# Query stage of a gated cross-attention block: other places for the normalisation, the weight remainders and the last stacks

**Profile.** The page is one execution under the profiler, slowest core; times in us unless marked ns, Lnnn a source line. Parts: engine busy times, 40 slices in busy tenths (PEclk is TensorE's granted clock), DMA queues, the critical chain, the costliest instruction groups (busy, mean ns, idle before and its releaser), DMA issues.

```text
span 2492.2 us, 48768 instructions
## 1 busy us (share of the span) xinstructions
PE 2390.7 (96%) x18361; PEld 1417.2 (57%) x18386; DVE 1435.4 (58%) x2522; ACT 1356.8 (54%) x2893; POOL 852.7 (34%) x857
## 2 busy tenths in 40 slices
PE   7997999999999999999999999858999999999999
PEld 5775466666666666666666666534555555544444
DVE  5664777777776777777777767634444444410000
ACT  4765688787787787877877877732111111110000
POOL 3563345555554645555646455410000000000000
PEclk9998999999999999999999999869999999999999
DMA  6684434343434343434444333334232333243451
GB/s 225 216 260 159 141 95 130 82 131 100 121 92 116 104 118 99 112 110 100 110 110 111 94 97 96 109 112 136 95 116 90 112 95 110 87 139 108 134 161 51
DMA packets 248971, 298.10 MB, mean 120 GB/s; under 512 B 110496, under 2 KB 205216, under 8 KB 248224
## 3 DMA queue, kind: packets, MB, share of 16 engines
q1 hardware_dynamic: 248736, 294.98, 40.8%
HBM read 196.22 MB, written 49.55 MB: 99 GB/s over the span
## 4 chain that ended last, share of the span: by engine, by line
PE 33%; POOL 31%; issue 31%; DMA 2%; DVE 1%; ACT 1%; POOLq 1%; SPq 0%; DVEq 0%; ACTq 0%
PE ps L1489 21%; POOL krs L664 13%; PE ps L1516 11%; POOL oinv L682 4%; POOL kms L659 3%; POOL qrs L625 3%; POOL osum L680 2%; POOL ca L694 2%; POOL osum L687 2%; POOL cn L708 1%; POOL oinv L684 1%; DMA stage<-x_normalised 1%; POOL qms L622 1%; POOLq L60 1%; ACT pf L897 0%
## 5 line engine op out<-in xcount | busy, mean ns | idle before, releaser
L1390 PE MATMUL ps<-wk,cpair 128*128 128x512 f16 x4608 | 1116.8, 379 | 8.2 <-DVE cpair L1104 6.9
L1217 DVE TENSOR_TENSOR plo<-pf,phi 125x448 f16<-125x448 f32 x768 | 504.7, 658 | 218.6 <-ACT phi L888 212.2
L1390 PEld LDWEIGHTS ps<-wk,cpair 128*128 128x128 f16 x4608 | 399.0, 97 | 382.4 <-issue 10.6
L897 ACT ACTIVATE pf<-ps 125x448 f32<-125x448 f32 x768 | 417.6, 544 | 244.7 <-PE ps L1408 232.0
L1489 PE MATMUL ps<-xnTh,w12q 128*128 128x512 f16 (+1 forms) x1408 | 480.1, 355 | 3.8 <-ACT xnTh L913 3.8
L1489 PE MATMUL ps<-xnTl,w12q 128*128 128x512 f16 (+1 forms) x1408 | 479.8, 354 | 0.0
L888 ACT ACTIVATE phi<-pf 125x448 f16<-125x448 f32 x768 | 444.3, 579 | 8.6
L664 POOL TENSOR_TENSOR krs<-kms,mhalf 125x8 f32<-125x8 f32 x192 | 328.6, 1712 | 15.1
L1408 PEld LDWEIGHTS ps<-qT,kst 128*125 128x125 f16 x1536 | 210.2, 139 | 149.8 <-DMA kst<-kpair 5.5
L1432 PE MATMUL ps<-val,phi 125*128 125x65 f16 x3072 | 281.9, 193 | 12.7 <-DVE plo L1217 12.2
L659 POOL TENSOR_TENSOR kms<-kss,keps 125x8 f32<-125x8 f32 x192 | 72.2, 376 | 623.5 <-DVE kss L1172 623.5
(11 more groups left out here) (112 smaller groups left out, 2667.0 us busy)
## 6 DMA issues: line engine op xcount, KB each, us to landing
gbuf<-in_wffn SPq DMA_DIRECT2D x66, 512.0 KB, 4.9
wraw<-in_wffn SPq DMA_DIRECT2D x66, 512.0 KB, 5.9
kst<-kpair SPq DMA_DIRECT2D x128, 250.0 KB, 4.6
cstream<-in_ctx SPq DMA_DIRECT2D x48, 500.0 KB, 4.4
craw<-in_ctx SPq DMA_DIRECT2D x48, 500.0 KB, 6.1
hid<-hidden SPq DMA_DIRECT2D x7, 2816.0 KB, 12.8
hidden<-hh SPq DMA_DIRECT2D x66, 256.0 KB, 2.1
kst<-kpair SPq DMA_DIRECT2D x128, 125.0 KB, 2.5
```

The source lines that it names most:

```text
L897: act.activation(pf[0:KW, e % 6, :], bank(3 + e % 3)[0:KW, 0:2 * S], ACT.Exp, bias=LN128, scale=SCALE).then_inc(p_ready, 1)
L1217: dve.tensor_tensor(plo[0:KW, e % 6, :, :], pf[0:KW, e % 6, :].rearrange("p (t n) -> p t n", t=2), phi[0:KW, e % 6, :, :], ALU.subtract).t ...
L1390: mm = pe.matmul(bank(pt)[:, :], cpair[:, n % RING, a, kc, :], wkp[g][:, w, kc, :], start=(kc == 0 and m == 0), stop=(kc == KC - 1 and m = ...
```

**Timings so far.**

| what | us |
|---|---|
| time, median of 3 (lowest, highest) | 2493.79 (2493.74, 2496.1) |
| the profiled execution: its time | 2493.99 |
| the profiled execution: its span | 2492.2 |
| TensorE busy | 2390.7 (96%) |
| VectorE busy | 1435.4 (58%) |
| ScalarE busy | 1356.8 (54%) |
| GpSimd busy | 852.7 (34%) |
| TensorE busy in 250 us to 275 us, of 25 | 24.68 |
| TensorE busy in 225 us to 250 us, of 25 | 13.92 |

**Task.**

```python
def _layernorm(x, axis=-1, eps=1e-05):
    m = jnp.mean(x, axis=axis, keepdims=True)
    v = jnp.var(x, axis=axis, keepdims=True)
    return (x - m) / jnp.sqrt(v + eps)

# x (8, 224, 1024), context (8, 750, 1024), 32 heads of 32, hidden 2816, all float32
def xattn(x, context, Wq, Wk, Wv):
    q = x @ Wq.T
    k_raw = context @ Wk.T
    v_raw = context @ Wv.T
    q = q.reshape(b, n, NHEADS, HEAD_DIM).transpose(0, 2, 1, 3)
    kv = jnp.concatenate([k_raw, v_raw], axis=-1).reshape(b, m, NHEADS, HEAD_DIM, 2)
    k, v = kv[..., 0].transpose(0, 2, 1, 3), kv[..., 1].transpose(0, 2, 1, 3)
    scores = jnp.einsum('bhnd,bhmd->bhnm', _rmsnorm(q), _rmsnorm(k)) * HEAD_DIM ** (-0.5)
    out = jnp.einsum('bhnm,bhmd->bhnd', jax.nn.softmax(scores, axis=-1), v)
    return out.transpose(0, 2, 1, 3).reshape(b, n, NHEADS * HEAD_DIM)

x = x + jnp.tanh(g_xattn[0]) * xattn(_layernorm(x), ctx, Wq, Wk, Wv)
x = x + jnp.tanh(g_ffn[0]) * bitlinear_ffn(_layernorm(x), w1, w2, w3)   # ternary weights
```

**Patch.** In a step of the query stage, VectorE takes the statistics of the x tile two steps ahead in the first half (it was the second), and scales it in the second half (it was after it); the remainder of a weight is made half a step after its high part. GpSimd's order follows. The first three context tiles are loaded at the start of the last step, and context tile 0 is split within it, before the last half is normalised. The wait for the whole stage before unit 0 is gone from TensorE, ScalarE, VectorE and GpSimd; the last two stacks of Q are transposed in unit 0 at r = 1 and 6 and copied out at r = 2 and 7. In units 0 and 1 the squares of a weight move from r = 2, 4 to r = 8, 10, and its split from one slice a slot at r = 14 to 21 to two at r = 18 to 21. The buffer wjunkb gets a place of its own.

```diff
-        W_B_SQUARES = {2: (0, 1), 4: (2, 3)}
-        W_B_SPLIT = {14 + n: n for n in range(KC)}
+        W_B_SQUARES = {8: (0, 1), 10: (2, 3)}
+        W_B_SPLIT = {18 + n: 2 * n for n in range(KC // 2)}
...
-        def phase_a_over(eng):
-
-            eng.wait_ge(qTa_ready, 2 * NT)
-            eng.wait_ge(qTb_ready, 2 * NT)
+        Q_TAIL = ((0, 1, 2), (1, 6, 7))
+
+        def q_tail(k, r, step):
+
+            if k:
+                return []
+            return [c for c, pe_step, out_step in Q_TAIL if r == (pe_step if step == "stack" else out_step)]
...
             def step_a(i, par, last):
+                if i == NT - 1:
+                    sp.wait_ge(xT_ready, NT)
+                    for n in range(3):
+                        load_ctx(n)
...
-            sp.wait_ge(xT_ready, NT)
-            for n in range(3):
-                load_ctx(n)
-            for c in range(2):
-                save_q(2 * NT - 2 + c, NT - 1, c)
+            load_ctx(3)
+            save_q(2 * NT - 2, NT - 1, 0)
+            load_ctx(4)
+            load_ctx(5)
+            save_q(2 * NT - 1, NT - 1, 1)
             for c in range(2):
                 sp.wait_ge(q_saved[c], 32 * NT)
...
                     if u == 0:
                         load_gates(0)
                         load_gates(1)
-                        for n in range(3, KT):
-                            load_ctx(n)
                         load_gates(2)
                         load_gates(3)
...
             def step_a(i, par, last):
                 q_rstd(2 * i)
-                q_rstd(2 * i + 1)
                 if not last:
                     x_rstd(i + 2, par)
+                q_rstd(2 * i + 1)
...
-                    if t == 3 and w_late(u):
+                    if t == 4 and w_late(u):
                         w_scale(w_late(u))
...
+                    if h == 2 * NT - 1:
+                        act.wait_ge(csc_ready, 1)
+                        ctx_high(0)
                     half_high(h, c)
...
-            for c in range(2):
-                half_out(2 * NT - 2 + c, NT - 1, c)
-
-
-            phase_a_over(act)
...
-            act.wait_ge(csc_ready, NC // CB)
-            ctx_high(0)
...
+                    for c in q_tail(k, r, "out"):
+                        half_out(2 * NT - 2 + c, NT - 1, c)
...
                         for n in splits(u, t):
+                            if r == 1:
+                                act.wait_ge(csc_ready, NC // CB)
                             ctx_high(n)
...
-                        w_high(w_late(u), range(W_B_SPLIT[r], W_B_SPLIT[r] + 1))
+                        w_high(w_late(u), range(W_B_SPLIT[r], W_B_SPLIT[r] + 2))
...
                     if c == 0 and (not last or last == NT - 2):
                         x_low(i + 1, 1 - par)
-                    if (i, c) in W_A_SPLIT:
-                        gw, kc = W_A_SPLIT[i, c]
+                    if c == 0 and not last:
+                        x_norm(i + 2, par)
+                    if c == 1 and not last:
+                        x_norm2(i + 2, par)
+                    late = (i, 0) if c else (i - 1, 1)
+                    if late in W_A_SPLIT:
+                        gw, kc = W_A_SPLIT[late]
                         w_low(gw, range(kc, kc + 2))
-                    if c == 1 and not last:
-                        x_norm(i + 2, par)
...
+                    if h == 2 * NT - 1:
+                        ctx_low(0)
                     half_norm(h, c)
-                if not last:
-                    x_norm2(i + 2, par)
...
             half_low(2 * NT - 1, 1)
-            for c in range(2):
-                half_out(2 * NT - 2 + c, NT - 1, c)
-
-
-            phase_a_over(dve)
             dve.memset(val[:, :, :, :, 2 * DH:VW], 1.0).then_inc(v3_ready, 1)
+            ctx_tables(NC // CB - 1)
+            dve.wait_ge(tanh_ready, 1)
+            dve.wait_ge(ctab_step, 5 * (NC // CB))
+            w_tables(0)
...
-            ctx_low(0)
...
+                    for c in q_tail(k, r, "out"):
+                        half_out(2 * NT - 2 + c, NT - 1, c)
...
-                    if w_late(u) and r == 10:
+                    if w_late(u) and r == 14:
                         w_norm(w_late(u), bank(2)[:, 256:256 + WQ])
...
-                        w_low(w_late(u), range(W_B_SPLIT[r], W_B_SPLIT[r] + 1))
+                        w_low(w_late(u), range(W_B_SPLIT[r], W_B_SPLIT[r] + 2))
...
             tiles_of_x(pe, step_a)
-            for c in range(2):
-                q_stack(2 * NT - 2 + c, c)
-
-
-            phase_a_over(pe)
...
+                    for c in q_tail(k, r, "stack"):
+                        q_stack(2 * NT - 2 + c, c)
...
-                        if w_late(u) and t == 2:
+                        if w_late(u) and t == 3:
                             w_sum(w_late(u), bank(2)[:, 256:256 + WQ])
-                        if w_late(u) and t == 3:
+                        if w_late(u) and t == 4:
                             pe.wait_ge(wfr_step, 2 * w_late(u) + 1)
```

More of the change, by code:

```diff
@@ L164, in flamingo_kernel @@
         craw = sb(pb, "craw", [P, 3, KC, KW], F32)
+        wjunkb = sb(pb, "wjunkb", [P, 2, 512], BF16)
         kst = sb(pb, "kst", [P, 2, HG, SK], F16)
@@ L167, in flamingo_kernel @@
         qT = sb(pb, "qT", [P, 2, HG, S], F16)
-        late = ExitStack()
-        wjunkb = sb(late, "wjunkb", [P, 2, 512], BF16)
-        late.close()
         pf = sb(pb, "pf", [P, 6, 2 * S], F32)
@@ L384, in load_stream, with load_ctx @@
                 sp.dma_start(cstream[:, n % 4, :, :], ctx_d[n, :, :, :]).then_inc(stream_in[n % 4], 16)
+            def load_ctx(n):
+                wait(sp, clo_ready, n - 2)
+                sp.dma_start(craw[:, n % 3, :, :], ctx_d[n, :, :, :]).then_inc(ctx_in[n % 3], 16)
             def step_a(i, par, last):
+                if i == NT - 1:
+                    sp.wait_ge(xT_ready, NT)
+                    for n in range(3):
+                        load_ctx(n)
                 if not last:
@@ L396, in step_a @@
                     load_w_kv(i // 6)
-            def load_ctx(n):
-                wait(sp, clo_ready, n - 2)
-                sp.dma_start(craw[:, n % 3, :, :], ctx_d[n, :, :, :]).then_inc(ctx_in[n % 3], 16)
             tiles_of_x(sp, step_a)
-            sp.wait_ge(xT_ready, NT)
-            for n in range(3):
-                load_ctx(n)
-            for c in range(2):
-                save_q(2 * NT - 2 + c, NT - 1, c)
+            load_ctx(3)
[3 more added lines that the diff above has]
+            save_q(2 * NT - 1, NT - 1, 1)
             for c in range(2):
@@ L650, in _ @@
             tiles_of_x(pool, step_a)
-            phase_a_over(pool)
             def k_rstd(T):
@@ L766, in ctx_squares, with ctx_high @@
                                accum_out=cssq[:, n:n + 1]).then_inc(cssq_ready, 1)
+            def ctx_high(n):
+                act.wait_ge(ctx_in[n % 3], 16 * (n // 3 + 1))
+                if n >= RING:
+                    act.wait_ge(kv_ready, last_use(n - RING))
+                act.activation(cpair[:, n % RING, 0, :, 0:KW], craw[:, n % 3, :, :], ACT.Copy,
+                               scale=csc[:, n:n + 1]).then_inc(chi_ready, 1)
             def half(h, c):
@@ L1021, in ctx_tables, with ctx_low @@
                                          op0=ALU.mult, op1=ALU.mult).then_inc(ctab_step, 1)
+            def ctx_low(n):
+                if n < RING:
+                    dve.memset(cpair[:, n, :, :, KW:P], 0.0).then_inc(pad_ready, 1)
+                dve.wait_ge(chi_ready, n + 1)
+                dve.scalar_tensor_tensor(out=cpair[:, n % RING, 1, :, 0:KW], in0=craw[:, n % 3, :, :],
+                                         scalar=csc[:, n:n + 1], in1=cpair[:, n % RING, 0, :, 0:KW],
+                                         op0=ALU.mult, op1=ALU.subtract).then_inc(clo_ready, 1)
             def half_sums(h):
```

**Estimate beforehand.** The prediction took TensorE to bound the query stage. It summed 10.5 us there plus 11 us at the passage less 7 us handed back to 14.5 us gained, giving 2479.3 us, range 2471 to 2487.

**Outcome.** Change in run time: -0.37%.

The changed kernel takes 2484.75 us (median of 10, 2482.52 to 2489.72) against 2494.57 us before: ratio 0.9963, interval 0.9953 to 0.9972, 9.8 us. The profiled execution after has a span of 2481.2 us.

A forecast was written before the change was run, and what follows sets the result against it.

The forecast's parts named there:

- the query stage: Steps between 40 and 300 us: with nothing added to TensorE, about 10.5 of its 12.7 us waits for xn gained.
- the passage: From the query stage's last stack to the first projection: the projection starts about 11 us earlier.
- the estimate of 4 us: At the passage: the first projection starts some 4 us after the stack, estimated from ScalarE's halves.
- What the passage hands back: Behind the passage: the wait for gate loads and the slower clock after it take back 7 us.
- the gates: Gate sum at r = 7: VectorE stands some 8 us, TensorE lacks a buffer about 6 us, slow clock 1 to 2 us.
- The doubled splits of the weights: Weight splits at r = 18 to 21: named with the gate wait and slow clock as what could end slower.
- The limit given for ending slower: Slower if gate wait, doubled splits and slow clock took over 20 us of TensorE's time; chance of slower 0.03.

**Why the prediction came out in its direction, and which of its steps missed.**

The main cause of the measured 9.8 us is the new order within the steps of the query stage: put into the kernel before by itself, it gave 2483.2 us against 2494.5 us, 11.3 us. The passage into the first unit, which the change moved forward as well, gave nothing as it was built: by itself it took 2495.2 us (ratio 1.0005, 0.9996 to 1.0013).

The prediction added up 10.5 us gained in the query stage and 11 us at the passage, less 7 us handed back behind it, 14.5 us. In one profiled execution of each kernel, at the same places of the program, the three were 11.0, 12.0 and 13.2 us, 9.8 us in all. (The spans of these two executions differ by 11.0 us, the medians by 9.8 us, so the exact agreement with the medians is chance.)

**The query stage, forecast 10.5 us gained because nothing would be added to TensorE: the size came out, that step did not.** TensorE waited 12.7 us between 40 and 300 us for the normalised tile of x, the most in steps where VectorE first made a weight's remainder. With statistics and scaling half a step earlier and the remainder half a step later, none of those waits is left. But others were added: by taking the statistics earlier, VectorE needs x sooner than it always arrives, and TensorE's waits for a half that VectorE had not yet normalised grew from 0.5 to 8.1 us. In step 8 the load of x stood behind a 2 MB weight, landed 11.4 us after its issue, and held VectorE for 6.66 us and TensorE, behind that half, for 6.04 us. With that weight issued behind x (and its squares half a step later), x landed in 5.3 us and the kernel took 2479.3 us instead of 2484.75 us. The Trainium skill, "DMA: Bandwidth & Descriptors", section "Queues, rings and completion order", says that "On each SDMA engine descriptors are consumed in ring order"; the trace agrees with it, with 11.4 us behind the weight and 5.3 us ahead of it.

That the stage's last stack still started 11.0 us earlier is in part luck. The waits alone give 12.7 less 7.6, some 5 us. Then, 5.0 us of lead stood already at the transposes of the third tile (43.64 us before, 38.60 us after), and only 0.82 us of it was a wait for the normalised tile; the rest stood in no term of the forecast. TensorE's granted clock was 0.63 from 20 to 30 us and 0.90 from 30 to 44 us before, 0.83 and 1.00 after. The passage alone, which keeps the old order in its steps, also led by 2.2 us at that place, so not all of it belongs to the order. Another 1.7 us came behind the last wait for x in the kernel before, at 200.46 us, where TensorE's granted clock was 0.93 until the last stack; in the changed kernel it was 1.00 there.

**The passage, forecast 11 us gained at the first projection of keys and values: 12.0 us, by the mechanism foretold.** The lead over the kernel before grew from 11.0 us at the last stack to 23.0 us at the first projection; it started 4.15 us after the stack began, where 4 us had been estimated. From 220.65 to 236.82 us is 16.2 us, so the estimate of 4 us gives 12.2 us and not the 11 us that went into the sum.

**What the passage hands back, forecast 7 us: this is the term that failed; it was 13.2 us** (a lead of 23.0 us down to 9.8 us in unit 2).

- VectorE's sums over the feed-forward weights (the gates) were forecast well. VectorE was to stand some 8 us for the first of these weights and stood 7.95; TensorE was to lack a buffer for about 6 us and waited 6.13; 1 to 2 us were to go to the lower clock, and the 24 matmuls behind the wait took 7.82 us where 5.34 is usual, 2.5 us. The lead fell by 8.8 us, to 14.2 us at a transpose of the keys (274.81 us before, 260.61 us after). With these sums at later places that wait is gone and the kernel took 2477.3 us, 7.5 us less and 5.9 us below the new order alone; so the passage can keep a part of what it wins.
- Left out was the next wait, the other 4.4 us. From the issue of the fourth weight to the first scores it takes 18.5 us before (270.97 to 289.50) and 18.8 us after (257.64 to 276.47), and 18.0 to 19.1 us in the four other runs that keep this load's place: the scores follow that load, whatever TensorE has gained. Before, the time showed as two waits of TensorE: 2.75 us for the keys' remainder, behind ScalarE's squares of the same weight, and 1.59 us for the stacked keys, with the granted clock at 1.00 behind them. The change moved the squares and so took the first wait away: the lead rose to 17.1 us at the next transpose of the keys (283.12 us before, 266.01 us after). Then the scores waited 6.18 us for the stacked keys in one piece, and the lead was 13.0 us at the first scores; the granted clock was 0.59 behind that wait, and the lead was 10.5 us four scores later. With the weight issued behind the first keys the kernel took 2480.9 us, 3.9 us less, and the first scores did not wait. That run also sent three context tiles out earlier, so the shares of weight and tiles are not told apart.
- The doubled splits of the weights, named as one way to end slower, cost little: in unit 1 TensorE waited 0.3 us for a remainder of the scores. (The limit given for ending slower, over 20 us handed back, was set a little low: the two gains of the sum make 21.5 us.)

So the forecast of 14.5 us missed the measured 9.8 by the second wait and its clock. 2484.75 us lies near the upper end of the forecast range, 2471 to 2487 us. No run has the three repairs (later sums, x ahead of its weight, keys ahead of theirs) together. Left open is why single executions of the changed kernel differ by up to 7 us; the mean granted clock goes with it, 0.980 to 0.981 in the four fastest and 0.976 in the slowest, but what sets it there is not shown.

**What to carry to other kernels.**

When a stage's start is moved forward, list every load that its first consumers need and when each goes out; a lead that the transfers don't share ends at the first of them, and the wait can be paid again in a lower clock behind it. Before an operation is put earlier in an engine's order, look at when its data lands in the worst step, not in the usual one: a small load that matters belongs ahead of a large one that doesn't yet. And where a change has two parts, a run of each part alone tells more than their sum: here the part that showed 12 us in the trace was worth nothing at the end, until the sums that it ran into were moved. When a forecast size comes out, add up the waits that went and those that came: here they gave some 5 of the 11 us.

**What the runs showed of the hardware.**

The same idle time did not always cost the clock. In the kernel before, TensorE idled 2.93 us in front of the transposes of x at 113.05 us and at 200.46 us; the eight transposes behind it took 1.09 us in the first case and 1.97 us in the second, where the matmuls that followed were slower too (0.78 us for the first; 0.48 us is usual there). What decided between the two is not shown. A wait removed may therefore bring more than its length.

```profile
200.46 1.97 PE L1302 MATMUL ps<-ident,xn 128*128 128x128 f32 x8 [2.93 <-DVE xn L955]
202.08 0.78 PE L1315 MATMUL ps<-wqhi,xhi 128*128 128x512 f32 x1
```

The clock's two levels are those of the Trainium skill, "TensorE: Matmul & The Clock Gate", section "Part 1: The HAM clock gate (the "warmup" mystery)", 1.2 GHz idle and 2.4 GHz busy; the trace agrees, with 0.50 granted from 232 to 240 us before and 1.00 in 243 to 270 us after.
